# Weights handed over turned, the image also by channel, three banks for tap products, group norm's sums on ScalarE

## What was changed

The host hands `Wq`, `Wproj`, the MLP's `W2` and the router over transposed, `w1`, `w3` and `w2` of the experts transposed and padded, and adds three arrays: the image by channel (`x_cm`), `Wkv` transposed and the MLP's `W1` transposed. The transposes of the image, of the small weights and of the expert weights leave TensorE. The image by token goes straight to `tok`, so ScalarE's copy is gone too. The sum of a channel and the sum of squared deviations from the group's mean come from two ScalarE passes with an accumulator. Tap products have three banks, the reduction one instead of two. The expert weights `w1` and `w3` are split into a high and a low part in eight pieces of 684 columns, the high part on ScalarE, the low part on GpSimd; `w2` is loaded whole after that.

```diff
             SEQ = (0, 2, 4, 6, 8, 1, 3, 5, 7)
-            TB = 2
+            TB = 3
...
@@ -285,53 +273,52 @@
                 h, j = divmod(g, TAPS)
                 w(eng, "rounds", (n * HALF + h - 1) * NR + LAST_ROUND[SEQ[j]])
 
-            xcm, tapb, convb, backb, misc = banks[0:2], banks[2:4], banks[4:6], banks[6], banks[7]
-            turnb = [convb[0], convb[1], backb, tapb[0]]
...
+                        sp.dma_start(tok[:, b * BT:(b + 1) * BT, :], x_t[:, b * BT:(b + 1) * BT, :]).then_inc(x_loaded[b % 2], 16)
+
+                    def load_xcm(b):
+                        sp.dma_start(xcm[b % 2][:, :], x_cm[:, b * PIX:(b + 1) * PIX]).then_inc(xcm_loaded[b % 2], 16)
+
...
-                        def turn():
-                            pe.wait_ge(x_loaded[1 - s], (n + s) * 8 + 16)
-                            w(pe, "redu_ready", HALF * (n + 1))
-                            for h in range(HALF):
-                                for j in range(CT):
-                                    ins = pe.transpose(xcm[h][:, j * P:(j + 1) * P], stage[1 - s][:, h * CT + j, :], ident)
-                            ins.then_inc(S["x_turned"], 1)
-
-                        def average(of, value, result):
+                        def average(of, value, result, at):
                             w(pe, of, n + 2)
-                            pe.matmul(misc[:, 0:1], cst[:, C_GN:C_GN + P], value[:, :], start=True, stop=True).then_inc(S[result], 1)
+                            pe.matmul(misc[:, at:at + 1], cst[:, C_GN:C_GN + P], value[:, :], start=True, stop=True).then_inc(S[result], 1)
 
                         def reduce(h):
-                            w(pe, "normed", HALF * (n + 2))
+                            w(pe, "normed", HALF * (n + 1) + h + 1)
+                            w(pe, "redu_high", HALF * (n + 1) + h)
                             if opening:
                                 pe.wait_ge(conv_loaded, 16 * N_CONV)
-                            pe.matmul(xcm[h][0:3 * RED, :], w_redT[:, :], norm[1 - s][:, 1 + 16 * h:17 + 16 * h, 1:1 + SIDE],
+                            pe.matmul(redb[0:3 * RED, :], w_redT[:, :], norm[1 - s][:, 1 + 16 * h:17 + 16 * h, 1:1 + SIDE],
                                       start=True, stop=True).then_inc(S["reduced"], 1)
 
-                        norm_parts = {0: turn, 4: lambda: average("cmean", cstat, "gmean"),
-                                      6: lambda: average("cvar", cvar, "gvar"),
-                                      12: lambda: reduce(0), 13: lambda: reduce(1)}
+                        norm_parts = {3: lambda: average("xmean", xmean, "gmean", 0),
+                                      6: lambda: average("xsquare", xsquare, "gvar", 1),
+                                      10: lambda: reduce(0), 13: lambda: reduce(1)}
                         for g in range(STEPS):
                             if has(0):
                                 w(pe, "redu_ready", HALF * n + g // TAPS + 1)
...
-                        def keep_x():
-
-                            act.wait_ge(x_loaded[1 - s], (n + s) * 8 + 16)
-                            act.activation(tok[:, bass.ds((n + 1) * BT, BT), :], stage[1 - s][:, :, :], ACT.Copy).then_inc(S["x_kept"], 1)
+                        def mean():
+                            act.wait_ge(xcm_loaded[1 - s], (n + s) * 8 + 16)
+                            w(act, "redu_ready", HALF * (n + 1))
+                            act.activation(redu_both[:, :], xcm[1 - s][:, :], ACT.Copy, scale=1.0 / PIX, accum_out=xmean[:, :]).then_inc(S["xmean"], 1)
+
+                        def square():
+                            w(act, "gmean_kept", n + 2)
+                            act.activation(redu_both[:, :], xcm[1 - s][:, :], ACT.Square, bias=gmean[:, 0:1], scale=1.0 / ROOT,
+                                           accum_out=xsquare[:, :]).then_inc(S["xsquare"], 1)
 
                         def deviation():
-                            w(act, "gsd_set", n + 2)
-                            act.activation(gsd[:, :], gvar[:, :], ACT.Sqrt, bias=eps5[:, 0:1]).then_inc(S["gsd"], 1)
+                            w(act, "gvar", n + 2)
+                            act.activation(gsd[:, :], misc[:, 1:2], ACT.Sqrt, bias=eps5[:, 0:1]).then_inc(S["gsd"], 1)
 
                         def normalise(h):
                             w(act, "gvec", n + 2)
                             act.activation(norm[1 - s][:, 1 + 16 * h:17 + 16 * h, 1:1 + SIDE],
-                                           xcm[h][:, :].rearrange("p (h w) -> p h w", w=SIDE), ACT.Identity,
+                                           xcm[1 - s][:, h * CHUNK:(h + 1) * CHUNK].rearrange("p (h w) -> p h w", w=SIDE), ACT.Identity,
                                            bias=gshift[:, 0:1], scale=grstd[:, 0:1]).then_inc(S["normed"], 1)
 
...
+                            act.activation(redu_full[h][r, :], redb[r, :], ACT.Identity, bias=col[r, BRED:BRED + 1])
+                            act.activation(redu[1 - s][h][0:3 * RED, :], redb[0:3 * RED, :], ACT.Identity,
                                            bias=col[0:3 * RED, BRED:BRED + 1]).then_inc(S["redu_high"], 1)
...
-                        norm_parts = {1: keep_x, 6: deviation, 8: lambda: normalise(0), 10: lambda: normalise(1),
-                                      12: lambda: reduced_high(0), 14: lambda: reduced_high(1)}
+                        norm_parts = {1: mean, 4: square, 6: deviation, 8: lambda: normalise(0), 9: lambda: normalise(1),
+                                      11: lambda: reduced_high(0), 14: lambda: reduced_high(1)}
...
-                            if has(1) and g in (13, 15):
-                                low_part((13, 15).index(g))
...
-                        def link(ins):
-
-                            ins.then_inc(S["chain"], 1)
-
-                        def linked(k):
-                            w(dve, "chain", CHAIN * (n + 1) + k)
-
-                        def stats():
-                            w(dve, "x_turned", n + 2)
-                            for h in range(HALF):
-                                ins = dve.bn_stats(bnst[:, h, :], xcm[h][:, :])
-                            link(ins)
-
-
-                        def channel_means():
-                            linked(1)
-                            dve.tensor_reduce(cstat[:, :], bnst[:, :, 1::3], AX.XY, ALU.add).then_inc(S["cmean"], 1)
-
                         def group_mean():
                             w(dve, "gmean", n + 2)
-                            link(dve.tensor_scalar(gmean[:, :], misc[:, 0:1], 0.25, None, ALU.mult))
-
-                        def deviations():
-                            linked(2)
-                            link(dve.tensor_scalar(dev4, bnst[:, :, 1::3], gmean[:, 0:1], None, ALU.subtract))
-
-                        def squares():
-                            linked(3)
-                            link(dve.scalar_tensor_tensor(dev4, bnst[:, :, 1::3], gmean[:, 0:1], dev4, ALU.subtract, ALU.mult))
-
-                        def variances():
-                            linked(4)
-                            link(dve.scalar_tensor_tensor(dev4, bnst[:, :, 2::3], 2.0 * HALF / PIX, dev4, ALU.mult, ALU.add))
-
-                        def channel_variances():
-                            linked(5)
-                            dve.tensor_reduce(cvar[:, :], dev4, AX.XY, ALU.add).then_inc(S["cvar"], 1)
-
-                        def group_variance():
-                            w(dve, "gvar", n + 2)
-                            dve.tensor_scalar(gvar[:, :], misc[:, 0:1], 0.25, None, ALU.mult).then_inc(S["gsd_set"], 1)
+                            dve.tensor_scalar(gmean[:, :], misc[:, 0:1], -1.0 / ROOT, None, ALU.mult).then_inc(S["gmean_kept"], 1)
 
                         def scale():
                             w(dve, "gsd", n + 2)
                             w(dve, "normed", HALF * (n + 1))
-                            link(dve.reciprocal(grstd[:, :], gsd[:, :]))
+                            dve.reciprocal(grstd[:, :], gsd[:, :]).then_inc(S["grstd"], 1)
 
                         def shift():
-                            linked(6)
-                            dve.tensor_scalar(gshift[:, :], gmean[:, :], grstd[:, 0:1], -1.0, ALU.mult, ALU.mult).then_inc(S["gvec"], 1)
+                            w(dve, "grstd", n + 2)
+                            dve.tensor_scalar(gshift[:, :], gmean[:, :], grstd[:, 0:1], ROOT, ALU.mult, ALU.mult).then_inc(S["gvec"], 1)
 
                         def t0(n, h):
                             w(dve, "conv_turned", HALF * n + h + 1)
+                            if h == 0:
+                                dve.wait_ge(x_loaded[s], (n - s) * 8 + 16)
                             tiles = tok[:, bass.ds(n * BT + h * CT, CT), :]
...
-                        norm_parts = {1: [stats], 2: [channel_means], 5: [group_mean, deviations, squares, variances, channel_variances],
```

(106 more changed lines are left out.)

171 lines of the change are left out of this document (57 added, 114 removed).

## The computation

```python
def _L0_conv_ref(x, W1, b1, W2, b2):        # K=3, G=8 groups of 16 channels
    wgt = jnp.einsum('bhwc,cd->bhwd', x, W1) + b1
    wgt = jnp.einsum('bhwd,de->bhwe', wgt, W2) + b2          # 9 tap weights per pixel and group
    wgt = wgt.transpose(0, 3, 1, 2).reshape(b, G, 1, kk, h, w)
...
    out = jnp.einsum('bgokhw,bgckhw->bgchw', wgt, out)       # sum of nine weighted, shifted images
...
def _L1_attn_ref(x, ...):                   # local and linear attention, then an MLP of 512
...
    m = jax.nn.gelu(h2 @ W1.T + b1, approximate=False) @ W2.T + b2
    return x + m

def _L1_ffn_ref(x, router_w, w1, w2, w3):   # 8 experts, each token goes to 2; hidden size 341
...
    h1 = jnp.einsum('nc,ehc->neh', flat, w1)
    h3 = jnp.einsum('nc,ehc->neh', flat, w3)
    h = jax.nn.silu(h1) * h3
    y = jnp.einsum('neh,ech->nec', h, w2)
    out = jnp.einsum('ne,nec->nc', gates, y)
...
def _gn(v, G=32, eps=1e-05):
    g = v.reshape(B_, H_, W_, G, C_ // G)
    m = jnp.mean(g, axis=(1, 2, 4), keepdims=True)
    s = jnp.var(g, axis=(1, 2, 4), keepdims=True)
    return ((g - m) / jnp.sqrt(s + eps)).reshape(v.shape)
...
x = x + _L0_conv_ref(_gn(x), ...)           # x is (8, 32, 32, 128), float32
t = _to_tokens(x)
t = t + _L1_attn_ref(_ln_t(t), ...)
t = t + _L1_ffn_ref(_ln_t(t), ...)
```

## Baseline

| what | before |
|---|---|
| median of 3 runs | 860.4 us (859.71 to 861.89) |
| the profiled execution's own time | 859.3 us |
| its span | 857.5 us |
| granted TensorE clock, mean | 0.959 |
| busy TensorE (matmul) | 760.2 us, 89% of the span |
| busy VectorE | 601.8 us, 70% |
| busy ScalarE | 462.6 us, 54% |
| busy GpSimd | 459.3 us, 54% |

### Its profile

The page is one execution under the profiler, slowest core; times in us unless marked ns, Lnnn a source line. Parts: engine busy times, 40 slices in busy tenths (PEclk is TensorE's granted clock), DMA queues, the critical chain, the costliest instruction groups (busy, mean ns, idle before and its releaser), DMA issues.

```text
span 857.5 us, 20264 instructions
## 1 busy us (share of the span) xinstructions
PE 760.2 (89%) x5349; PEld 645.8 (75%) x5349; DVE 601.8 (70%) x2017; ACT 462.6 (54%) x1260; POOL 459.3 (54%) x519
## 2 busy tenths in 40 slices
PE   4888989847688899897999999999989999999993
PEld 2333333236688898886889989999989999999992
DVE  5699988855568776676668877555544656688886
ACT  4232333025665667754575647667666555566661
POOL 1111111104677788797127777477777774456663
PEclk9799999968799999998999999999999999999997
DMA  6011000031000000000201112332323332346674
GB/s 189 26 35 40 24 0 0 1 86 45 2 1 1 1 2 2 2 1 1 67 7 55 54 54 65 81 86 82 86 76 86 101 93 68 91 138 169 182 207 130
DMA packets 60360, 52.24 MB, mean 61 GB/s; under 512 B 9612, under 2 KB 53348, under 8 KB 60260
## 3 DMA queue, kind: packets, MB, share of 16 engines
q1 hardware_dynamic: 50688, 33.24, 14.8%
q0 software_dynamic: 8448, 17.45, 5.9%
q10 hardware_dynamic: 1124, 0.34, 0.2%
HBM read 28.30 MB, written 22.69 MB: 59 GB/s over the span
## 4 chain that ended last, share of the span: by engine, by line
PE 63%; DVE 6%; issue 5%; ACT 3%; DMA 1%; POOL 0%; DVEq 0%; SPq 0%; ACTq 0%; POOLq 0%
PE bank L1560 10%; PE bank L1909 7%; PE bank L1533 5%; PE bank L1546 5%; PE bank L1535 5%; PE bank L1534 5%; PE bank L829 3%; PE bank L863 2%; PE bank L1518 2%; PE bank L1892 2%; PE bank L1865 2%; PE bank L1894 2%; PE bank L1893 2%; PE bank L870 1%; PE bank L835 1%
## 5 line engine op out<-in xcount | busy, mean ns | idle before, releaser
L1464 POOL DMA_INDIRECT mixed<-yt,sidx x136 | 131.4, 966 | 88.5 <-ACT yt L1618 55.2
L1560 PE MATMUL bank<-w2T,hmt 128*128 (+1 forms) x816 | 113.7, 275 | 0.0
L639 DVE TENSOR_TENSOR res<-bank,norm 128x512 f32<-128x512 f32 x144 | 95.2, 686 | 18.2 <-PE bank L391 16.5
L1560 PEld LDWEIGHTS bank<-w2T,hmt 128*128 128x128 f32 (+1 forms) x816 | 102.0, 192 | 0.1
L1637 DVE TENSOR_TENSOR hm<-bank,sl 128x342 f32<-128x342 f32 x136 | 69.8, 513 | 37.2 <-ACT sl L1585 33.9
L489 POOL TENSOR_TENSOR redu<-redu_full,redu 32x512 fp32r<-32x512 f32 x16 | 20.2, 1277 | 130.3 <-ACT redu L461 130.3
L1631 DVE TENSOR_TENSOR xl<-bank,xh 128x128 fp32r<-128x128 f32 x136 | 39.4, 290 | 63.9 <-ACT xh L1580 60.8
L1315 POOL DMA_INDIRECT xs<-hx,didx x64 | 61.8, 966 | 33.3 <-issue 18.9
L391 PEld LDWEIGHTS bank<-redu,w_taps 128*128 128x128 f32 x144 | 25.3, 193 | 71.8 <-DVE res L639 44.9
L391 PE MATMUL bank<-redu,w_taps 128*128 128x512 f32 x144 | 64.0, 485 | 14.5 <-DVE res L639 13.6
L1585 ACT ACTIVATE sl<-bank 128x342 f32<-128x342 f32 x136 | 62.1, 457 | 16.6 <-PE bank L1535 5.9
(11 more groups left out here) (313 smaller groups left out, 2138.7 us busy)
## 6 DMA issues: line engine op xcount, KB each, us to landing
xg<-xs SPq DMA_DIRECT2D x136, 65.0 KB
res<-mixed SPq DMA_DIRECT2D x14, 512.0 KB, 4.4
stage<-in_x SPq DMA_DIRECT2D x8, 512.0 KB, 4.1
out<-tok SPq DMA_DIRECT2D x14, 256.0 KB
mixed<-yt,sidx POOLq DMA_INDIRECT x136
res<-in_L_ffn_w SPq DMA_DIRECT2D x1, 1364.0 KB, 6.7
raw<-in_L_ffn_w SPq DMA_DIRECT2D x8, 128.0 KB
w2T<-in_L_ffn_w SPq DMA_DIRECT2D x8, 128.0 KB
```

Of the source, the lines that this page charges most:

```text
L639: dve.tensor_tensor(prod[t].rearrange("p (h w) -> p h w", w=SIDE), tapb[g % TB][:, :].rearrange("p (h w) -> p h w", w=SIDE), norm[s][:, 16 ...
L1464: pool.indirect_dma_start(mixed, bass.IndirectOffsetOnAxis(sidx[n % RY][:, :], 0), yt[n % RY][:, :], None).then_inc(scattered[n % RS], 16)
L1560: ins = pe.matmul(y_bank(n)[:, 0:P], hmt[n % 2][0:m, k, :], w2T[0:m, c], start=(k == 0), stop=(k == len(HT) - 1))
```

## On the chip

Faster: a run takes 2.2% less time than it did.

The changed kernel takes 839.7 us (837.99 to 841.25, 4 runs) against 860.1 us (858.34 to 861.89, 4 runs): a ratio of 0.9775, 95% interval 0.9751 to 0.9799, so 2.25% less. The profiled execution of it took 841.25 us, the slowest of the four, with a span of 839.4 us and a mean granted clock of 0.960.

The account below looks back on a forecast made before the run. VectorE was taken to bound the convolution (18.11 of 20.00 us busy) and TensorE the next stage (39.89 of 40 us). Terms: 25 + 11 + 3 - 4 = 35 us saved, so 825 us, range 811 to 841 us.

Parts of the forecast that it names:

- Work taken off VectorE: Convolution: two statistics passes and six small steps leave VectorE, 2.4 us for each of seven images, 17 us saved.
- The third bank: Convolution: TensorE can run further ahead, so 0.7 us of VectorE's idle time per image comes back, 5 us saved.
- Opening: Start of the kernel: with no weight turns there, the first taps start perhaps 3 us earlier.
- Weight turns in the MLP: Stage after attention, TensorE the limit: 72 weight transposes vanish, 11 us saved, and perhaps 3 us of waits come back.
- GpSimd's subtractions: MLP steps 1 to 4: eight pieces of 1.7 us between normalisations TensorE waits for, 1 us lost per step, 4 us.
- The strongest opposite case: Hand-overs stall taps 3 us per image, GpSimd's pieces cancel the vanished turns: near 864 us; slower by over 0.3%: chance 0.03.

## Review

### Why the prediction held as a total, and where its steps failed

The forecast was 825 us, range 811 to 841, against a measured 839.7 us, 2.25% less than before: the direction was right and the gain too large by 14.7 us, which left the result 1.3 us inside the range. What moved the time is VectorE's lighter load in the convolution together with the third bank for tap products: over the taps VectorE was busy 114.4 us instead of 130.9, and the stretch shrank from 154.3 to 134.3 us, which is the whole gain. Neither does it alone as far as it was run: with the lighter load and two banks the kernel took 857.3 us, and with three banks and the two statistics passes back on VectorE 847.3 us. The largest error lay in the MLP stage, where 10 us less were forecast and 2.8 us more were measured.

**Work taken off VectorE, 17 us forecast because VectorE sets the pace.** The amount of work was right: seven images at 2.4 us, against 16.5 us less busy time. That it would turn into time by itself was not (next paragraph). With the two statistics passes added again the kernel took 847.3 us, 7.7 us more; with eight transposes of each image added again on TensorE 839.6 us, no change. So VectorE sets the pace of the changed convolution, and the image transposes that left TensorE were not what counted.

**The third bank, 5 us forecast as an extra.** Here the sum of the convolution came out too high (25 us forecast, 20.4 measured with the opening) and the reasoning was wrong. The forecast took VectorE's relief as worth 17 us by itself. With two banks and the new chain the kernel took 868.4 us, and with the sums, copies and turns back at their old places 857.3 us, only 0.24% less than before the change, although VectorE's busy time over the taps is 116.5 us there, against 130.9. With two banks VectorE had 14.4 us less work but stood idle 12.4 us more ahead of its tap products (30.6 us for 18.2), and TensorE stood idle 20.5 us ahead of its taps in turn; with three banks the two are 16.8 and 4.4 us. From one image to the next took 18.5 us before the change, 18.0 us with the lighter load and two banks, 15.9 us with three. That the statistics passes had been time in which TensorE caught up with the next products is my reading of this and was not tried by itself. So over the taps the relief alone brought 3.4 us (154.3 to 150.9) where 17 were forecast, and the third bank on top of it 16.6 us (150.9 to 134.3) where 5 were. The third bank without any relief was not run; with three banks and the two statistics passes added again, VectorE's busy time 122.6 us, the kernel took 847.3 us, 1.4% less than before.

**Opening, 3 us forecast.** Missed. The first taps came at 20.2 us instead of 20.6 (at 19.3 to 19.9 us in the profiled executions of the six other kernels with the new opening). The turns of weights are gone, but ScalarE now waited until 15.6 us for the last small load (2.30 us idle) before it could empty the single reduction bank, and the second reduction stood behind that bank until 17.6 us.

**Weight turns in the MLP, 11 us and 3 us of waits forecast.** Mis-sized. With the subtractions moved to VectorE, so that none stands in GpSimd's order, the stage from the first normalisation to the last residual took 145.5 us against 150.0 before: 4.5 us, not 14, with VectorE's eight added passes in it. TensorE's busy time fell by 7.6 us (143.3 to 135.7), and its idle time rose from 6.7 to 9.8 us. The 11 us added up busy times of pipelined transposes; eight of them, those of an image, took 1.03 us in the timeline of the kernel before, so 72 fill 9.3 us, and part of that became waiting.

**GpSimd's subtractions, 4 us lost forecast.** Mis-sized, and half of its mechanism was missing. They cost 7.3 us: the stage took 152.8 us with them on GpSimd and 145.5 us with them on VectorE. The forecast mechanism, normalisations that come late behind the subtractions, is worth 2.9 us: with the normalisation moved ahead the stage took 149.9 us. The other 4.4 us went where the forecast did not look: while GpSimd subtracts two arrays in SBUF, a small VectorE operation takes up to 1.6 us instead of 0.2 us, the chain of small operations that it belongs to grows, TensorE waits up to 3.6 us behind it, and the granted clock over the stage is 0.94 instead of 0.96. TensorE's idle time makes up 1.8 of the 4.4 us and its busy time 2.6 us. That the stretching causes both follows from the order of events in the trace; no run took away the stretching and left all else.

The strongest opposite case, hand-overs between ScalarE, TensorE and VectorE stalling the taps by 3 us per image, did not come about with three banks: TensorE stood idle 4.4 us ahead of its taps in all, and adding VectorE's passes again made the kernel slower by about their own length. Its terms come to less than its 864 us: 3 us for each of seven or eight images and 14 us of vanished turns, less the 4 us that the sum had already taken off, give 856 to 859 us.

That VectorE and GpSimd block each other is stated in the Trainium skill, page "SBUF — State Buffer", section "Who interferes with whom": a VectorE instruction with two SBUF inputs, or in a two-port mode, and a GpSimd instruction that reads SBUF exclude each other for a whole instruction. The trace agrees for GpSimd's two-input subtractions: a VectorE operation with two inputs took 1.53 us beside one of 1.68 us. One with a single input took 1.61 us beside one of 1.64 us; whether it ran in a two-port mode no trace here shows. Beside GpSimd's one-input normalisations of 0.43 us the trace agrees only in part: sixteen VectorE operations with two inputs between 398 and 409 us kept their 0.17 to 0.20 us, while three between 421 and 425 us took 0.31 to 0.35 us instead of 0.17 to 0.22.

### What to carry to other kernels

Here work taken off the busiest engine became time only once the engine that feeds it could run further ahead (3.4 us with two banks, 20.0 us with three), so count how many results the feeding engine may be ahead before forecasting such a gain. Places laid out for one depth of buffers did not fit another: the same two banks took 868.4 us at places for three and 857.3 us at their old ones. Before large two-input work goes to an idle GpSimd, look at what VectorE does in the same microseconds, and keep what another engine waits for ahead of it in GpSimd's order.

### What the runs showed that I had not expected

The stretching was already in the kernel before, at the end of the attention. Its timeline, VectorE and GpSimd:

```profile
385.42 2.36 DVE L733 SCALAR_TENSOR_TENSOR rvar<-rvar,rhalf 128x48 f32<-128x48 f32 x1
387.81 2.26 DVE L116 TENSOR_SCALAR rvar<-rvar 128x48 f32<-128x48 f32 x1
390.11 0.19 DVE L117 TENSOR_SCALAR rguess<-rvar 128x48 int32<-128x48 int32 x1
```

```profile
385.36 2.35 POOL L1100 TENSOR_TENSOR tok<-tok,res 128x1024 f32<-128x1024 f32 x1
387.67 2.35 POOL L1093 TENSOR_TENSOR tok<-tok,bdown_row 128x1024 f32<-128x1024 f32 x1
```

L733 takes 2.36 us and L116 2.26 us while GpSimd adds two arrays (2.35 us each); L117, which starts once GpSimd is done, takes 0.19 us.

Where the sums and turns stand decided TensorE's clock. Between the two runs with two banks the waits at the tap products were equal to within 0.5 us, but with the places of three banks the clock lay at 1.2 GHz in parts (a mean of 0.92 over the taps, against 1.00 with the old places): the 384 matmuls of the sums took 58.8 us busy instead of 52.9, the 144 of the tap products 70.6 instead of 63.0, and the kernel 11.0 us more.

The windows of the changed kernel give the granted clock as 1.00 from the start, but TensorE is at the lower level there until 31.5 us: no change of the clock is recorded before that, and the matmuls tell. Groups from 26 to 30 us of the changed kernel, then of the run with GpSimd's normalisation ahead, whose clock rises at 26.8 us:

```profile
L338 PE MATMUL bank<-res 128*32 128x512 f32 x16 | 3.9, 1061 | 0.0
```

```profile
L338 PE MATMUL bank<-res 128*32 128x512 f32 x16 | 2.9, 805 | 0.0
```

From 34 to 38 us the same matmuls take 604 ns in the changed kernel. The two kernels are the same up to the end of the attention, yet VectorE's first addition comes at 37.10 us in one and at 34.59 us in the other, and from then on both take 15.9 us per image. So executions of the same convolution differ here by about 2.5 us, the slower being the one whose clock rose later, and a difference of that size between two totals needs the stages beside it.
